# Attention on one core: projections in half pieces through a PSUM bank of their own, two maxima banks, three stack buffers, value products in two parts

## The edit

Pieces of one bank (bank 6) replace the two-bank units for x, q, k, v, the turned result and the output projection inside the loop: each runs as two halves in two slots, through a bank that only they and the turned maxima use, and the ring of two units is left to the exponentials. The maxima keep two banks. There are three sets of stacks, of values and of `xo`; q's half of a stack is stored and loaded before k is ready, and the loads for b+2 wait for the last scores of b-1, no longer for those of b. Values are made for b+2 and x is turned for b+3. The lead of the maxima grows to five slots. The 16 value products of four heads run as 4 and 12 in two slots. VectorE does its maxima first in every slot, and the normalisation of a sequence ends one sequence later. Ahead of the loop, k and v of sequence 1 are projected between the maxima waves of sequence 0.

```diff
...
+STACKS = 3
...
-        MAIN, MAXIMA, MAX_BANKS, OUTPUTS = 2, 4, 3, 7
+        MAIN, MAXIMA, MAX_BANKS, PIECE, OUTPUTS = 2, 4, 2, 6, 7
...
+        xo = [sb(f"xo{p}", [P, NT, D], F32) for p in range(3)]
...
+        q_stack = [sb(f"q_stack{p}", [P, PAIRS, TOK], F16) for p in range(STACKS)]
+        k_stack = [sb(f"k_stack{p}", [P, PAIRS, TOK], F16) for p in range(STACKS)]
+        values = [sb(f"values{p}", [P, NT, HEADS, VW], F32) for p in range(3)]
...
-        LEAD = 4
-        AT_TURN2, AT_OUT3, AT_V, AT_TURN3, AT_X, AT_Q, AT_OUT0, AT_A = 1, 2, 3, 4, 5, 7, 8, 8
-        AT_K, AT_TURN0, AT_O, AT_OUT1, AT_TURN1, AT_MAX, AT_OUT2 = 10, 11, 11, 13, 15, 16, 18
+        LEAD = 5
+        AT_Q, AT_K, AT_V, AT_A, AT_O, AT_M, AT_X = (0, 1), (4, 6), (9, 11), (7, 8), (14, 16), 15, (17, 19)
+        AT_OUT3, AT_OUT0, AT_OUT1, AT_OUT2 = 2, 7, 12, 17
+        AT_TURN2, AT_TURN3, AT_TURN0, AT_TURN1 = 0, 5, 10, 15
+        AT_RSTD, AT_NORM = 19, 1
...
+            ORDER += [(b, f"e{k}") for k in range(KEYS)]
...
+        PIECES = [(2, "x0"), (2, "x1")]
+        for b in range(SEQS):
+            for k in range(KEYS):
+                for name, at, s in (("q", AT_Q, b + 2), ("k", AT_K, b + 2), ("a", AT_A, b - 1), ("v", AT_V, b + 2),
+                                    ("o", AT_O, b - 1), ("x", AT_X, b + 3)):
+                    if k in at and (ahead(s) if name in "qkvx" else s >= 0):
+                        PIECES.append((s, f"{name}{at.index(k)}"))
+                if k == AT_M and b + 1 < SEQS:
+                    PIECES.append((b + 1, "m"))
...
+            def store_parts(s, half):
+                sp.wait_ge(parts_ready, 2 * s + half + 1)
+                for part in range(2):
+                    sp.dma_start(parts_dram[s, half, part].rearrange("m f n -> f m n"),
+                                 parts[:, part, 2 * half:2 * half + 2, :]).then_inc(parts_stored, 16)
+                sp.wait_ge(parts_stored, 64 * s + 32 * (half + 1))
+            def load_stack(s, half):
+                stack, rows = ((q_stack[s % STACKS], Q_PARTS), (k_stack[s % STACKS], K_PARTS))[half]
+                for j, part in enumerate(rows):
+                    src = parts_dram[s, half, part].rearrange("m (r a i) n -> a i (m r) n", a=2, i=HS)
+                    for a in range(2):
+                        row = a * HALF + j * HS
+                        sp.dma_start(stack[row:row + HS, :, :], src[a]).then_inc(stack_full[s % STACKS], 16)
...
             for b in range(SEQS):
                 if b == SEQS - 1:
                     load_early()
-                if b + 2 < SEQS:
-                    store_parts(b + 2)
-                    load_stacks(b + 2, 0)
+                if ahead(b + 2):
+                    if b:
+                        bank, use = spot(b - 1, f"e{KEYS - 1}")
+                        sp.wait_ge(main_filled[bank], use + 1)
+                    for half in range(2):
+                        store_parts(b + 2, half)
+                        load_stack(b + 2, half)
+                if b >= 2:
+                    store_normed(b - 2)
+                if b + 3 < SEQS:
+                    load_x(b + 3)
...
-                if b + 2 < SEQS:
-                    bank, use = spot(b, f"e{KEYS - 1}")
-                    sp.wait_ge(main_filled[bank], use + 1)
-                    load_stacks(b + 2, 1)
...
-                    if quad == 1 and b + 2 < SEQS:
-                        low_parts(b + 2, 0)
-                    if quad == 2 and b + 2 < SEQS:
-                        low_parts(b + 2, 1)
+                    if quad in (0, 1) and ahead(b + 2):
+                        low_parts(b + 2, quad)
                     mask_rest(b, quad)
-                    if quad == 2 and 1 <= b < SEQS - 1:
+                    if quad == 1 and ahead(b + 1):
                         residual(b + 1)
...
+            def project_piece(s, kind, c):
+                if kind == "q" and c == 0:
+                    parts_free(s)
+                piece_of(s, f"{kind}{c}")
+                split(kind, c, piece).then_inc(piece_freed, 1)
...
+            for c in range(KC):
+                copy_piece(2, "x", c, xT)
             for b in range(SEQS):
                 for k in range(KEYS):
                     exps(b, k)
+                    if ahead(b + 2) and k in AT_Q:
+                        project_piece(b + 2, "q", AT_Q.index(k))
+                    if ahead(b + 2) and k in AT_K:
+                        project_piece(b + 2, "k", AT_K.index(k))
...
+                    if b and k in AT_A:
+                        copy_piece(b - 1, "a", AT_A.index(k), attnT)
+                    if ahead(b + 2) and k in AT_V:
+                        take_values_piece(b + 2, AT_V.index(k))
...
+                    if ahead(b + 3) and k in AT_X:
+                        copy_piece(b + 3, "x", AT_X.index(k), xT)
+                    if b and k == AT_RSTD:
+                        rsqrt_guess(act, nc, norm, norm_sems, b - 1)
...
-                    i, use = max_spot(s, wave, a)
-                    dve.wait_ge(max_filled[i], use + 1)
+                    i = a
+                    dve.wait_ge(max_filled[i], max_use(s, wave) + 1)
...
-                dve.wait_ge(maxima_turned, s + 1)
-                mx = ps[0:HEADS * NT, OUTPUTS, 0:P]
+                dve.wait_ge(piece_filled, PTH[s, "m"] + 1)
+                mx = piece[0:HEADS * NT, 0:P]
...
-                                       ALU.subtract).then_inc(max_ready, 1)
+                                       ALU.subtract).then_inc(piece_freed, 1)
+                dve.wait_ge(piece_freed, PTH[s, "m"] + 1)
+                v.memset(norm["tmp"][:], 0.0).then_inc(max_ready, 1)
...
+            def residual_piece(s, c):
+                if c == 0:
+                    dve.wait_ge(x_added, s + 1)
+                dve.wait_ge(piece_filled, PTH[s, f"o{c}"] + 1)
+                tiles = slice(2 * c, 2 * c + 2)
+                v.tensor_tensor(res[:, tiles, :].rearrange("p t d -> p (t d)"), piece,
+                                xo[s % 3][:, tiles, :].rearrange("p t d -> p (t d)"), ALU.add).then_inc(piece_freed, 1)
+                dve.wait_ge(piece_freed, PTH[s, f"o{c}"] + 1)
+                if c:
+                    v.memset(norm["tmp"][:], 0.0).then_inc(res_ready, 1)
...
             for wave in range(KEYS):
                 maxima(0, wave)
+                if wave == 2:
+                    first_lows(1, 1)
             split_maxima(0)
             for wave in range(LEAD):
                 maxima(1, wave)
+            steps = None
             for b in range(SEQS):
                 for k in range(KEYS):
...
                     if max_wave(b, k):
                         maxima(*max_wave(b, k))
-                    if b and k == AT_MAX + 2:
-                        finish(b - 1, steps)
+                    if b and k == AT_TURN2:
+                        normalise_heads(b - 1, 2)
+                    if b and k == AT_TURN3:
+                        normalise_heads(b - 1, 3)
+                    if k == AT_TURN0:
+                        normalise_heads(b, 0)
+                    if k == AT_TURN1:
+                        normalise_heads(b, 1)
+                    if b + 1 < SEQS and k == AT_M:
+                        split_maxima(b + 1)
+                    if b and k in AT_O:
+                        residual_piece(b - 1, AT_O.index(k))
+                    if b and k == AT_O[1] + 1:
+                        steps = spread(b - 1)
+                    if b >= 2 and k == AT_NORM:
+                        finish(b - 2, steps)
...
+            def turn_piece(s, name, c, src):
+                piece_free(s, f"{name}{c}")
+                for t in range(NT):
+                    last = t_.transpose(piece[:, t * P:(t + 1) * P], src[:, t, c * P:(c + 1) * P], ident[:])
+                last.then_inc(piece_filled, 1)
...
-                for t in range(NT):
-                    for c in range(KC):
-                        last = t_.matmul(dst[:, t // 2, (t % 2) * D:(t % 2 + 1) * D], src[:, c, t * P:(t + 1) * P],
-                                         w_of(c), start=(c == 0), stop=(c == KC - 1))
-                last.then_inc(done, 1)
+            def project_rows_piece(s, name, c, src, w_of):
+                piece_free(s, f"{name}{c}")
+                rows_projected(piece, (2 * c, 2 * c + 1), src, w_of).then_inc(piece_filled, 1)
...
-                if wave in (0, KEYS // 2):
-                    pe.wait_ge(stack_full[s % 2][wave // (KEYS // 2)], 16 * 12 * (s // 2 + 1))
+                if wave == 0:
+                    pe.wait_ge(stack_full[s % STACKS], 16 * 12 * (s // STACKS + 1))
                 banks = []
                 for a in range(2):
-                    i, use = max_spot(s, wave, a)
-                    wait(pe, max_freed[i], use)
-                    banks.append((ps[:, MAXIMA + i, :], max_filled[i]))
+                    wait(pe, max_freed[a], max_use(s, wave))
```

(103 more changed lines are left out.)

204 lines of the change are left out of this document (73 added, 131 removed).

## The computation

```python
x = encodings                                  # 8 sequences x 512 tokens x 256, 16 heads of 16
qkv = x @ attn_W + attn_b                      # q, k, v per head
scores = einsum('bhki,bhqi->bhkq', k, q) / 4   # every key k against every query q
scores = where(k_index <= q_index, scores, -10000)
prob = softmax(scores, over keys)
combined = einsum('bhkq,bhkl->bhql', prob, v)
x = layernorm(x + combined @ out_W + out_b)
# then a mixture-of-experts block with a second layernorm, which the change leaves as it is
```

## The kernel as it stood

| | before |
|---|---|
| time, median of 3 runs | 1400.27 us (1399.1 to 1401.64) |
| the profiled execution's own time | 1396.11 us |
| its span | 1394.3 us |
| mean granted TensorE clock | 0.836 |
| PE busy | 973.2 us (70%) |
| DVE busy | 969.2 us (70%) |
| ACT busy | 855.7 us (61%) |
| POOL busy | 461.9 us (33%) |

### Its profile

One profiled execution on the slowest core, in us unless ns is written; L12 is line 12 of the kernel. 1 busy time (PEld: TensorE's weight loads), 2 busy tenths in 40 slices (PEclk: granted clock), 3 DMA queues, 4 the chain that ended last, 5 costly groups with the idle time before them and its releaser, 6 DMA issues.

```text
span 1394.3 us, 20700 instructions
## 1 busy us (share of the span) xinstructions
PE 973.2 (70%) x6481; PEld 560.3 (40%) x6481; DVE 969.2 (70%) x2488; ACT 855.7 (61%) x1188; POOL 461.9 (33%) x494
## 2 busy tenths in 40 slices
PE   8386776868776775666327767178787888862996
PEld 5032333424242333332115545044455666541664
DVE  3964655565656523696877999549987998984885
ACT  4053544545354452544757989447787999991797
POOL 0121323222322222987600000275434433105750
PEclk9567988889797886866558788679998999995999
DMA  4202121211302104823222555486443544315552
GB/s 134 84 31 77 35 74 55 68 49 60 92 31 62 29 31 132 201 85 129 93 65 76 191 187 172 164 281 218 151 122 104 170 145 143 92 48 164 147 164 76
DMA packets 114000, 154.46 MB, mean 111 GB/s; under 512 B 19456, under 2 KB 89563, under 8 KB 113767
## 3 DMA queue, kind: packets, MB, share of 16 engines
q1 hardware_dynamic: 96490, 99.49, 22.8%
q0 software_dynamic: 17408, 53.64, 12.6%
HBM read 87.53 MB, written 65.22 MB: 110 GB/s over the span
## 4 chain that ended last, share of the span: by engine, by line
DVE 18%; ACT 15%; PE 14%; issue 7%; POOL 4%; DMA 3%; SPq 1%; ACTq 0%; POOLq 0%; DVEq 0%
PE exp_ps L2135 4%; ACT ct L1534 3%; ACT ct L1545 2%; DVE state L1960 2%; DVE rb L1876 2%; DVE rb L1874 2%; POOL xg L1391 2%; PE exp_ps L2113 2%; ACT L1546 2%; DMA rs_dram<-rb 2%; ACT e_xT L1458 1%; DVE ct L1852 1%; POOL xg L1424 1%; DVE rb L1894 1%; ACT ct L1523 1%
## 5 line engine op out<-in xcount | busy, mean ns | idle before, releaser
L594 DVE CUSTOM_DVE_ANT_0 masked<-att_ps,mask_q 128x256 bf16<-128x256 f32 (+3 forms) x512 | 220.8, 487 | 165.5 <-PE att_ps L751 163.7
L528 ACT ACTIVATE probs<-att_ps 128x1024 f32<-128x1024 f32 x160 | 161.4, 1032 | 200.0 <-PE att_ps L756 199.2
L435 POOL TENSOR_SCALAR_AFFINE_SELECT probs<-probs 128x256 f32<-128x256 f32 (+2 forms) x160 | 82.9, 547 | 332.2 <-ACT probs L528 332.2
L1391 POOL DMA_INDIRECT xg<-rs_dram,pos x64 | 71.5, 1117 | 238.3 <-DMA rs_dram<-rb 206.8
L2113 PE MATMUL exp_ps<-e_ident,state 128*128 128x128 f32 x400 | 62.4, 308 | 103.0 <-DVE state L1960 31.8
L2135 PE MATMUL exp_ps<-w_top,h_hl 128*128 (+2 forms) x280 | 85.9, 370 | 63.3 <-issue 31.5
L751 PE MATMUL att_ps<-k_stack,q_stack 48*128 48x256 f16 (+3 forms) x512 | 74.6, 352 | 74.3 <-DVE row_max L594 46.4
L2252 PE MATMUL exp_ps<-e_xT,w 128*128 128x128 f16 x432 | 103.3, 240 | 29.3 <-DVE e_xT L1667 26.0
L826 PE MATMUL att_ps<-probs,values 128*32 128x512 f32 (+3 forms) x1024 | 105.6, 568 | 5.5 <-DVE attn L628 5.3
L2254 PE MATMUL exp_ps<-e_xT,w 128*128 128x128 f16 x432 | 103.5, 240 | 0.0
L2253 PE MATMUL exp_ps<-e_xT,w 128*128 128x128 f16 x432 | 100.6, 234 | 0.0
(11 more groups left out here) (290 smaller groups left out, 2566.3 us busy)
## 6 DMA issues: line engine op xcount, KB each, us to landing
rs_dram<-rb SPq DMA_DIRECT2D x18, 1024.0 KB, 4.5
xg<-xs_dram SPq DMA_DIRECT2D x72, 130.0 KB, 2.1
rs_dram<-rb SPq DMA_DIRECT2D x18, 512.0 KB, 2.9
parts_dram<-parts SPq DMA_DIRECT2D x32, 256.0 KB, 2.5
xv_dram<-state SPq DMA_DIRECT2D x16, 512.0 KB, 4.4
q_stack<-parts_dram SPq DMA_DIRECT2D x96, 64.0 KB, 2.3
k_stack<-parts_dram SPq DMA_DIRECT2D x96, 64.0 KB, 2.3
x_in<-in_L_attn_encodings SPq DMA_DIRECT2D x8, 512.0 KB, 4.3
```

The costliest lines, as they stand in the source:

```text
L528: nc.scalar.activation(probs[:, quad % 2, 2 * wave:2 * wave + 2, :], src, ACT.Exp).then_inc(free, 1)
L594: return v.tensor_tensor_reduce(masked[:, bank, cols], ps[:, MAXIMA + bank, cols], mask_q[:, TOK - n:], 1.0, LOWEST, ALU.add, ALU.max, row ...
L1391: g_.indirect_dma_start(cb1(t)[:, k, :], None, rs1_dram, IndirectOffsetOnAxis(pos[:, 2 * t + k:2 * t + k + 1], 0)).then_inc(cb_full[t % CB ...
```

## Forecast, written ahead of the run

TensorE's in-order program was taken to bound the attention loop, the rest being waits: 1400 - 52.5 - 8 - 4 - 10 + 14, about 1340 us, with 1308 to 1370 us in 8 cases of 10.

## Measured

The kernel now needs 3.5% less time.

The changed kernel takes 1352.96 us, the median of 5 runs (1344.73 to 1358.29), against 1400.27 us before. The ratio is 0.9652 with a 95% interval of 0.9629 to 0.9675, so the change is worth about 47 us. The profiled execution took 1344.73 us (its span is 1343.0 us), the fastest of the five, so its trace shows some 8 us less than the median has.

The account below looks back on a forecast made before the run.

Parts of the forecast that it names:

- TensorE's in-order program and its waits bound the loop: Attention loop: TensorE's in-order program bounds it, busy 46.52 of 60 us against VectorE's 35.35 and ScalarE's 29.46; the rest is waits.
- Four causes of waits go, 52.5 us in six sequences, and some 8 us more: Loop: stack loads 21.2 us, residual's PSUM unit 16.2, maxima's turn 7.7, k's evacuation 7.4; smaller waits and other sequences about 8.
- New waits of 14 us: Two maxima banks, the single piece bank and VectorE's later jobs add two 1 us waits per sequence, about 14 in seven.
- A clock nearer 1, worth 10 us: Loop: with fewer stops the clock stands nearer 1 than 0.87, saving some 10 us more of TensorE's time.
- The start gains 4 us, as the second sequence's projections go between maxima that VectorE bounds: Start: interleaving these projections with the first maxima, VectorE busy 18.52 of 20 us at clock 0.50, saves about 4 us.
- The strongest way to a slower time is a lockstep of TensorE and VectorE over the maxima: Maxima: one more 0.67 us wait in each of 140 slots returns 94 us, about 1434 us; slower given 0.08.

## Looking back

### Why the prediction was right in its total, and wrong in several of its steps

The main cause of the measured gain is that the attention loop became 83.9 us shorter (446.1 to 362.2 us between the first and the last exponential), because TensorE waited less and ran at a higher clock: 58.2 us less idle, and 25.8 us less busy for the same matmuls, at a granted clock of 0.95 and not 0.85. (Two more traces with the same loop, from runs that changed only the start, took 365.1 and 370.8 us for it.) A slower start took 31.3 us of the gain back. The forecast of 1340 us (1308 to 1370) held the measured 1352.96 us partly by luck, as two errors of opposite sign met: the loop gave some 27 us more than forecast (83.9 for 56.5), and the start 35 us less (31.3 lost for 4 gained).

- "TensorE's in-order program and its waits bound the loop." Right. All that was gained lies in TensorE's idle time and its clock; VectorE and ScalarE do the same work in a loop that is a fifth shorter.
- "Four causes of waits go, 52.5 us in six sequences, and some 8 us more." The four were right: in the loop the waits for the stack loads (27.7 us), for the residual (17.2), for the heads before the maxima's turn (8.9) and of the output projection for k's evacuation (7.4) are gone, 61.2 us. The smaller ones were priced too low, as they fell from 24.5 to 3.6 us. And one reason was wrong: the stack loads were said to be held back until the last scores. They were not. A third stack set alone left the kernel before at 1399.25 us with 27.0 us of these waits. The loads were late because GpSimd made k's low part (what its f16 copy leaves, one subtraction) behind the masks of the third group of four heads; with that one instruction moved the kernel before took 1376.41 us and the waits were 3.0 us.
- "New waits of 14 us." Right in kind, too small: they are 24.9 us in the loop. The wait for VectorE's maxima grew by 15.3 us (26.2 to 41.5), and the pieces' bank added 9.6 us (5.6 for ScalarE to empty it between two halves, 4.0 for the split maxima).
- "A clock nearer 1, worth 10 us." Right in its sign and too small: 25.8 us between the two traces, and still 18 against the longest of three traces of this loop (315.1 us busy). The step took the stops to be what lowers the clock. They do: late low parts put back into the changed kernel gave six stops, 58.0 us in all, the clock of the loop dropped to 0.86, its busy time was 16 to 23 us longer, and the kernel took 1422.62 us. But stops are not needed for it: with five of the kernel before's six waits for stack loads removed, the clock stayed at 0.85, and it fell after 20 us in which TensorE was busy for 12.5 with no wait above 2.7 us. It fell where TensorE had less to do beside scores and maxima, and so it did elsewhere: the changed kernel has a clock of 1.00 up to 380 us, and 0.77 and 0.76 in the 40 us behind it, where the projections for later sequences have ended and TensorE is busy for 14.1 and 13.5 us of 20. Moving the projections of v and of the output closer together took the changed kernel to 1368.06 us and the clock of its loop to 0.90, with 3.5 to 11.1 us more of busy time and 8.9 more of idle time. Putting the value products in one part took it to 1370.41 us by idle time (18.7 us more in the loop), with a busy time inside the spread of those three traces. So the spread over the slots shortens waits and, by these traces, seems to help the clock; how much of the clock's rise it makes stays open. The Trainium skill, in TensorE: Matmul & The Clock Gate, section Loop structure matters more than you think, says that the order of the loop decides whether TensorE keeps its full clock, and shows a long wait for DMA as what loses it and VectorE emptying PSUM as harmless. The run with the late low parts agrees (0.74 in the 14 us after a stop of 9.30 us, 1.00 ahead of it); where there was no long wait the clock fell all the same, among short waits for VectorE, and there the measurement decides.
- "The start gains 4 us, as the second sequence's projections go between maxima that VectorE bounds." This step failed: the first exponential came 31.3 us later (102.2 us for 70.9). The forecast counted what the new order saves and left the two banks out of the only stretch where maxima run back to back. With two banks TensorE waits 1.47 to 1.62 us before a wave and not 0.9, and a wave comes every 2.1 to 2.2 us and not every 1.5. A third bank lent to just the first sequence's 20 waves cut their stretch from 52.1 to 40.5 us. The new order was no saving either: TensorE stood for 9.43 us before the first stacks with the projections still to do. Putting them ahead again moved the first exponential to 95.3 us and the time to 1344.25 us.
- "The strongest way to a slower time is a lockstep of TensorE and VectorE over the maxima." The mechanism is real. In the loop it cost 15.3 us more, where the fear was 94; at the start it cost about the 0.67 us that was said of each wave.

Of the loop's 83.9 us the runs account for about 20 by the earlier low part, 10 by an earlier residual, and none by the third stack set in the schedule of before. The two runs that only moved work cost 17.4 us (the value products in one part) and 15.1 us (the pieces together) on the medians. They were not tried together, so they need not add up, and even their sum leaves some 20 us. The ring of two units left to the exponentials, the lead of five slots, VectorE's order and the third set within the new schedule were not tried alone; what each is worth stays open.

### What to carry to other kernels

When one engine's in-order program bounds a loop, look for the work between its short waits as well as at the waits: spreading matmuls evenly over the slots paid in shorter waits on the partner engine and, it seems, for the projections and the output in clock too; bunching either kind cost 15 to 17 us with the same work. When a load is late, follow it back through every in-order program to the instruction that was ready and stood behind another; here it was one subtraction on GpSimd worth some 25 us, not the buffers that the code waited on. Before a few us of busy time are put down to a change, look at how far two traces of the same code lie apart; here the same loop differed by 7.6 us. And price a smaller ring of buffers in the stretch where its users run back to back, however short that is: the loop hardly felt two banks, and the start did.

### What the runs showed of the hardware that was not expected

- The granted clock fell to half without any long idle time: in the run of the kernel before with only k's low part moved, TensorE was busy for 2.7 of the 6 us from 227 to 233 us, with gaps of at most 1.4, and in the next 6 us the clock was 0.50, the lower of its two levels. The same 16 value products took 2.36 us at full clock and 4.49 us at half.
- Splitting those products did not make them shorter at full clock: 2.36 us in one part, 1.07 and 1.50 us in two.
- Stack loads of 128 KB took 4.5 us in the median to land in the changed kernel, those of 64 KB in the kernel before 2.3. It is not the traffic at the start: the small ones took 2.3 us there too, and the large ones 4.6 in the loop. So the changed kernel's first wave, which needs a whole set, waited 9.43 us and began at 36.95 us, though q's half had been sent ahead; in the kernel before it needs half a set and began at 34.61 us without a wait.
